# The ReLU of a gated product moved from ACT in the output stage to POOL in the convolution stage

**Profiler page.** One profiled execution on the slowest core, in us unless ns is written; L12 is line 12 of the kernel. 1 busy time (PEld: TensorE's weight loads), 2 busy tenths in 40 slices (PEclk: granted clock), 3 DMA queues, 4 the chain that ended last, 5 costly groups with the idle time before them and its releaser, 6 DMA issues. The chain is left out here.

```text
span 1240.8 us, 24970 instructions; the slowest of 8 cores (1225.8 to 1240.8 us)
## 1 busy us (share of the span) xinstructions
PE 1093.4 (88%) x7744; PEld 952.6 (77%) x7744; DVE 655.4 (53%) x826; ACT 577.1 (47%) x778; POOL 225.3 (18%) x805
## 2 busy tenths in 40 slices
PE   4765899994998999999997998999999999578787
PEld 4765899994898999999996997999999998122222
DVE  3566677761236666666664335666666665122222
ACT  3543666662224555555554233555555554334333
POOL 1110000001003333333332003333333332000000
PEclk9887899997899999999999898999999999789888
DMA  9992699999556989899888554899888995999997
GB/s 226 271 275 77 213 339 339 341 345 266 146 167 153 228 229 228 228 229 226 230 228 209 165 167 114 226 232 228 227 230 218 236 231 150 239 306 312 309 308 238
DMA packets 130193, 289.37 MB, mean 233 GB/s; under 512 B 26709, under 2 KB 51882, under 8 KB 130048
## 3 DMA queue, kind: packets, MB, share of 16 engines
q1 hardware_dynamic: 122896, 262.79, 77.1%
q0 software_dynamic: 3360, 11.80, 3.7%
q10 hardware_dynamic: 3808, 13.17, 2.9%
HBM read 194.70 MB, written 93.00 MB: 232 GB/s over the span
## 5 line engine op out<-in xcount | busy, mean ns | idle before, releaser
L505 PE MATMUL psC<-y_high,mat_high 128*128 128x256 f32 x1152 | 365.8, 318 | 7.5 <-DVE mat_low L588 7.5
L505 PE MATMUL psC<-y_high,mat_low 128*128 128x256 f32 x1152 | 345.2, 300 | 0.0
L505 PE MATMUL psC<-d,mat_high 128*128 128x256 f32 x1152 | 344.8, 299 | 0.0
L584 DVE TENSOR_TENSOR d<-d,y_high 128x1086 fp32r<-128x1086 f32 x192 | 247.9, 1291 | 138.3 <-POOL d_top L630 128.7
L505 PEld LDWEIGHTS psC<-y_high,mat_high 128*128 128x128 f32 x1152 | 222.1, 193 | 15.8 <-issue 8.0
L505 PEld LDWEIGHTS psC<-d,mat_high 128*128 128x128 f32 x1152 | 223.4, 194 | 0.0
L505 PEld LDWEIGHTS psC<-y_high,mat_low 128*128 128x128 f32 x1152 | 222.8, 193 | 0.0
L545 ACT CAST y_high<-d 128x1086 fp32r<-128x1086 f32 x192 | 209.4, 1091 | 11.9 <-DMA d<-y_d 11.1
L557 ACT ACTIVATE shared<-psC 128x272 f32<-128x272 f32 x192 | 76.5, 398 | 269.1 <-PE psC L512 269.1
L688 PE MATMUL psD<-g,w_out 96*96 96x512 f32 x268 | 137.6, 667 | 46.4 <-ACT g L669 40.1
L493 PE MATMUL psC<-feat,shared 112*128 112x192 f32 x768 | 135.7, 341 | 33.8 <-DMA shared<-in_basis 33.7
(11 more groups left out here) (86 smaller groups left out, 1163.5 us busy)
## 6 DMA issues: line engine op xcount, KB each, us to landing
d<-y_d SPq DMA_DIRECT2D x384, 271.8 KB, 4.6
y_d<-y SPq DMA_DIRECT2D x64, 544.0 KB, 5.5
g<-g_d SPq DMA_DIRECT2D x33, 768.0 KB, 20.1
shared<-in_basis SPq DMA_DIRECT2D x96, 224.0 KB, 2.9
g_d<-shared SPq DMA_DIRECT2D x192, 104.0 KB
y_d<-y SPq DMA_DIRECT2D x64, 272.0 KB, 5.0
xp<-in_x_patches SPq DMA_DIRECT2D x17, 768.0 KB, 12.2
xr<-in_x_tiles SPq DMA_DIRECT2D x33, 384.0 KB, 16.8
```

What stands on the lines that cost most here:

```text
L505: pe.matmul(out[:, j * NT:(j + NJ - 1) * NT].rearrange("p (j r) -> p j r", r=NT), mat[mk][:, t // 2 % 2, start:start + 128], view(parts[yk ...
L584: v.tensor_tensor(own.bitcast(F32R), own, y_high[:, t % H_RING, :, 0:USED].bitcast(F32), ALU.subtract).then_inc(low_set, 1)
```

**Starting point.**

| | before |
|---|---|
| median of 3 runs | 1241.24 us (1238.69 to 1250.82) |
| the profiled execution: its time, its span | 1242.3 us, 1240.8 us |
| spans of the eight cores | 1225.8 to 1240.8 us |
| busy over the span: PE, DVE, ACT, POOL | 1093.4, 655.4, 577.1, 225.3 us |
| 420 to 700 us (280 us, convolution): PE, DVE, ACT, POOL | 270.56, 170.79, 142.12, 87.67 us |
| 1045 to 1241 us (196 us, output): PE, DVE, ACT; DMA share | 145.47, 44.28, 67.02 us; 0.93 |

**Computes.**

```python
x = einsum('oc,bchw->bohw', w_in, groupnorm(x_in))          # 96 -> 384 channels
x = irfft2(rfft2(patches_8x8(x)) * fft_filt)                # filter of each 8x8 patch
x1, x2 = split(dwconv3x3(x, w_dw))                          # 192 channels each
x = gelu(relu(dwconv3x3(x1, w_dw3))) * relu(dwconv5x5(x2, w_dw5))
out = x_in + einsum('oc,bchw->bohw', w_out, x)              # 192 -> 96 channels
```

**Patch.** In the convolution stage POOL takes the maximum with zero of each channel's gated product, in place, and of the `gt_top` tile after every 16th channel. It does so for channel t - 2 after the copies of channel t; at the start of a chunk of 96 the two channels before it are rectified first, and the last two come at the end. SP's stores wait for POOL's semaphores `cut` and `top_cut` instead of DVE's. In the output stage ACT's rectification is gone: PE waits for the loads, and ACT only issues the stores. The gate itself is unchanged.

```diff
@@ stage_conv
-        gelu_set, gated = sem("gelu_set"), sem("gated")
-        top_gelu, top_gated = sem("top_gelu"), sem("top_gated")
+        gelu_set, gated, cut = sem("gelu_set"), sem("gated"), sem("cut")
+        top_gelu, top_gated, top_cut = sem("top_gelu"), sem("top_gated"), sem("top_cut")
             def store(t):
-                sp.wait_ge(gated, t + 1)
+                sp.wait_ge(cut, t + 1)
...
-                    sp.wait_ge(top_gated, t // TOPS + 1)
+                    sp.wait_ge(top_cut, t // TOPS + 1)
...
+            def rectify(t):
+                pool.wait_ge(gated, t + 1)
+                part = gt[:, t % G_RING]
+                pool.tensor_scalar(part, part, 0.0, None, ALU.max).then_inc(cut, 1)
+                if t % TOPS == TOPS - 1:
+                    pool.wait_ge(top_gated, t // TOPS + 1)
+                    part = gt_top.rearrange("p t m -> p (t m)")
+                    pool.tensor_scalar(part, part, 0.0, None, ALU.max).then_inc(top_cut, 1)
             for t in range(HID):
                 if t % CHUNK == 0:
+                    for n in range(max(t - 2, 0), t):
+                        rectify(n)
...
                 pool.wait_ge(small_in, t + 1)
+                if t % CHUNK > 1:
+                    rectify(t - 2)
+            for n in range(HID - 2, HID):
+                rectify(n)
@@ stage_out
-            def rectify(n):
-                act.wait_ge(g_in[n % RING], 16 * (n // RING + 1))
-                part = g[:, n % RING, :, 0:spans[n][1]]
-                act.activation(part, part, AF.Relu).then_inc(rectified, 1)
-
-            rectify(0)
             for n, (at, size) in enumerate(spans):
-                if n + 1 < len(spans):
-                    rectify(n + 1)
                 act.wait_ge(added, n + 1)
...
-                pe.wait_ge(rectified, n + 1)
+                pe.wait_ge(g_in[n % RING], 16 * (n // RING + 1))
```

More of the change, by code:

```diff
@@ L648, in stage_out @@
         x_in = [sem(f"xd_in{k}") for k in range(RING)]
-        rectified, summed, added = sem("rectified"), sem("summed"), sem("added")
+        summed, added = sem("summed"), sem("added")
         out_st = [sem(f"out_st{k}") for k in range(RING)]
```

**Forecast.** The prediction took a closed DVE-POOL chain of 4.0 us per channel, in place of PE's 3.07 us pace, to bound the convolution stage. It summed 1241 + 175 - 5 = 1411 us, range 1370 to 1465 us.

**Effect.** New time over old: 1.180, so slower.

The changed kernel takes 1464.95 us (median of 4 runs, 1462.67 to 1465.9), the kernel before 1239.97 us (4 runs, 1237.85 to 1250.82). The ratio is 1.180, with a 95% interval of 1.176 to 1.183: 225 us slower.

A forecast was written before the change was run, and what follows sets the result against it.

The forecast's parts named there:

- one chain per channel: Convolution stage: gate, rectification, copies and subtraction close into 4.0 us per channel, 0.93 over PE's pace, adding 175 us.
- the ring: Convolution stage: the predicted closed loop of DVE's gate and subtraction with POOL's rectification and copies, 4.0 us per channel.
- The step that was mis-sized: Convolution stage, POOL's rectification of one channel: estimated at 0.42 us, taken as 0.5 us because it also reads.
- The other terms of the chain: Convolution stage: gate 0.44, hops 0.1 and 0.11, copies 1.21, subtraction 1.29, matrices 0.31, about 0.04 more; 3.50 us.
- Slack of PE, the stores and the ring slots: Convolution stage: stores, ring slots and PE have slack against the 4.0 us chain and add nothing.
- The output stage: ACT loses 64.1 us of work but sat idle 103.1 us, mostly waiting for loads; 5 us taken off.
- The rival, that POOL runs ahead and no chain closes: Convolution stage: chain never closes, only the output stage's 1.9 us steps count; about 1233 us, no separate chance given.

**Why the prediction was right, and 54 us short.**

**The direction and the mechanism were right.** The prediction said that the rectification closes one chain per channel: DVE's gate, POOL's rectification, POOL's edge copies, DVE's next subtraction, which stands ahead of DVE's next gate. That is the main cause of the measured 1465 us against 1240. In the trace of the changed kernel all 192 subtractions wait for POOL's copies, 443.1 us in all, and POOL waits 413.3 us for the gates; the time from one subtraction to the next goes from PE's 3.07 us to 4.20 us. With the same work put behind the gate of three channels ago, in place of two, the kernel took 1303.2 us, 162 us less. With the wait kept and the work cut to two elements it took 1328.6 us, 85 us over before. Both parts of the chain's cost are thus seen: the wait alone closes the ring (3.52 us with almost nothing in it), and the rectification lengthens it to 4.20 us.

**The step that was mis-sized is the rectification.** The prediction took 0.5 us for it, from a memset's 0.89 ns per element and a short copy's 0.18 us. It measured 0.885 us, with 0.84 us from its start to that of the next copy. Against 0.208 us for the same instruction on two elements, in the run with the work cut, that is 2.5 ns per element: a rate read from an instruction that only writes didn't carry over to one that reads, takes a maximum and writes. The other terms of the chain (gate, copies, subtraction, matrices and the steps between) were taken as 3.50 us and measured 3.36 us, in the main since an instruction of DVE begins up to 0.09 us before the one ahead of it ends; this error hid part of the first. So the pace came out at 4.20 and not 4.0 us, which is some 38 us over 188 channels.

**A term was left out: the `gt_top` tile.** This second product tile is rectified after every 16th channel, which takes 1.48 us, 12 times; the prediction had no term for it. 10 of them fall between two subtractions of a chunk and make the distance 5.37 us in place of 3.93: 10 x 1.44 = 14 us. Together with the 38 us this is the gap of 52 us between the 175 us predicted for the convolution stage and the 227 us measured. That the median, 1464.95 us, still lies inside the stated range of 1370 to 1465 us is luck: it is 0.05 us from the end, and two of the four executions took longer than 1465.

**Slack of PE, the stores and the ring slots: right.** The prediction held that none of them adds to the chain. PE waits 158.4 us before its first matmuls, ACT's 497.8 us of waits before the GELU all end with PE and none with a store, and the gate waits only 6.9 us for ACT. PE's granted clock between the first and the last subtraction fell from 0.98 to 0.90, that is, its lower level of 1.2 GHz was granted for a larger part of the time than before, after PE had become idle between channels; with the wait alone it stayed at 0.98 and the ring still cost its 85 us. The 4.20 us are made up of steps of DVE and POOL alone, so in the changed kernel too the clock followed the loss and didn't make it.

**The output stage: small, as predicted.** The prediction took off 5 us. With the changed output stage alone, the ratio to before is 0.996 (0.993 to 0.999), 5 us with an interval of 1 to 9, while the medians differ by 2.7 us; in the changed kernel the stretch after the last subtraction is 3.1 us shorter on the mean of the cores. So 2 to 3 us are more likely than 5. PE's wait for ACT's rectification there, 40.1 us, became a wait for the loads of 40.7 us.

**The rival, that POOL runs ahead and no chain closes (1233 us), fell.** Yet there was something between the two that the prediction didn't see. With the chain opened, by the gate of three channels ago (1303 us) or by no wait at all (1295 us), the kernel doesn't come back to 1240 us, because POOL's rectification then meets DVE's subtraction and takes 1.9 us. With memsets in its place, 209 us of POOL's time, it took 1242.6 us. In the changed kernel this meeting costs nothing, as the ring keeps the two apart: its 192 rectifications took 883 to 891 ns.

**What to carry to other kernels.**

Before work is put on an engine with idle time, draw what that engine releases: an instruction with a wait in an in-order program delays all that stands behind it, and if what stands behind releases the engine waited for, the lag in channels decides whether a ring closes. Add up the ring from start to start and compare it with the pace; here one more channel of lag was worth 162 us, and POOL's idle time (it was busy for 18% of the span before) said nothing about it. Price an instruction from a row of its own kind, one that reads as well as writes, and see which instruction of DVE it will run beside.

**What the runs showed of the hardware that I had not expected.**

A POOL instruction that reads SBUF is held by DVE's subtraction, which reads two SBUF tiles. With the gate of three channels ago the 128x272 maximum, begun 0.11 us after the start of the 1.29 us subtraction, took 1.92 us (median 1920 ns over 192) and ended 0.74 us after it; with DVE idle or in its gate it takes 879 to 891 ns. POOL's 128x64 copies are held as well: in the kernel before, 37 of 192 began with 0.15 us or more of a subtraction to go, took up to 1.30 us in place of 0.24, and ended 0.09 to 0.10 us after it. Two things aren't held: memsets (512 elements take 0.53 us beside the subtraction and elsewhere), and reads beside DVE's gate, which reads one tile in SBUF and one in PSUM (the 64x64 copies take 0.29 us there, 0.28 with DVE idle). DVE gave way too, but less: the 128x448 subtraction (L588), begun as the held maximum went on, took 0.83 us in place of 0.62, and ended with the maximum.

The Trainium skill, in "SBUF — State Buffer", section "SBUF: two separate sides", describes a pair of ports shared by GpSimd and VectorE as "an **exclusive lock**, not a bandwidth split", which a DVE instruction with two SBUF inputs takes only against a GpSimd instruction that reads SBUF, and says that the other one fully blocks. By that rule the memsets should pass and the maximum and the copies should wait for the subtraction, and this is what the runs show. That the 128x448 subtraction lost only 0.21 us beside a maximum that had 0.83 us still to go is not what a full block would look like; the measured number stands.

The Trainium skill's "Perfetto Trace Analysis", in its section on GPSIMD Engine Instruction, advises to time such instructions by the spacing of their starts and not by the reported duration. Here the two differ little: 0.84 us of spacing against 0.885 us.
